# Products of a symmetric matrix: two terms in the last product, the low half of h through the whole matrix, and a finer mixed preparation

## What was changed

In `project` the high half of h still goes through the high and low halves of U. Its low half now goes through the high half of the whole G, all sixteen blocks: below the diagonal the blocks are stored as well, and the diagonal blocks, doubled, lie in unused places of the low half's tile. In `gram` both halves of z meet the high half of h alone. Counted in products of 128 x 256 for each matrix, layer and sample, `project` goes from 30 to 36 and `gram` from 24 to 16. The first low product of `project` now waits for both halves of the low h. The preparation has new steps (`LT`, six fp32 transposes for each of the four matrices; `LW`, their scaled copies on ScalarE), the lists of the head take sample a's first layers in among the steps of the preparation, and the loop bodies have a new order, on TensorE with the cut between one round and the next at another place.

```diff
@@ -33,7 +33,7 @@
 ORDER = {
     "load": {
         "head": """
-            W0C a0X W0M W1M W2M W3M b0X W4M W5M W6M W7M A0X B0X""",
+            W0C W0M a0X W1M W2M W3M b0X W4M W5M W6M W7M A0X B0X""",
...
@@ -41,84 +41,84 @@
     },
     "pe": {
         "head": """
-            W0AD W0MR W0SQ0 W0SQ1 W0SQ2 W0SQ3 W1MR W1SQ0 W1SQ1 W1SQ2 W1SQ3 W2MR W2TU W3PR0 W3PR1 W3PR2 W3PR3
-            W3MR W4SQ0 W4SQ1 W4SQ2 W4SQ3 W4MR W5SQ0 W5SQ1 W5SQ2 W5SQ3 a0QA W5MR W6TU W7PR0 W7PR1 W7PR2 W7PR3
-            a0AH0 a0AH1 W6MR a0QK a0AT0 a0AT1 a0AT2 a0AT3 a0OT b0QA b0AH0 b0AH1 a1T b0QK a1G0 a1G1 a1L0 a1L1
...
+            W0AD W0MR W0SQ0 W0SQ1 W0SQ2 W0SQ3 W1SQ0 W1MR W1SQ1 W0LT a0QA W1SQ2 W1SQ3 W2TU a0AH0 W3PR0 a0AH1 W2MR
+            W3PR1 W3PR2 W3PR3 a0QK W1LT W4SQ0 W3MR W4SQ1 W4SQ2 a0AT0 W4SQ3 W5SQ0 W4MR a0AT1 a0AT2 a0AT3 W4LT
+            W5SQ1 W5SQ2 W5SQ3 W6TU a0OT W5MR W7PR0 W7PR1 a1T W7PR2 W7PR3 W5LT a1G0 W6MR a1G1 a1L0 a1L1 a1GG a1GL
+            a1TG a1V0 a1TL b0QA a1RL b0AH0 b0AH1 a1V1 a1KT a1V2 a1V3 b0QK a1Y0 a1Y1 b0AT0 a2S b0AT1 b0AT2 a3T
...
         "loop": """
-            A0QA A0AH0 A0AH1 b1T A0QK b1G0 b1G1 b1L0 a3T b1L1 a3G0 a3G1 a3L0 a3L1 a3GG a3GL b1GG a3TG a3V0 a3TL
-            a3RL b1GL b1TG a3V1 b1V0 b1TL b1RL b1V1 a3KT a3V2 a3V3 b1KT b1V2 b1V3 a3Y0 a3Y1 b1Y0 b1Y1 A0AT0
-            A0AT1 A0AT2 A0AT3 B0QA A0OT b2S B0AH0 B0AH1 A1T A1G0 B0QK A1G1 A1L0 b3T A1L1 b3G0 b3G1 b3L0 b3L1
-            b3GG b3GL A1GG b3TG b3V0 b3TL b3RL A1GL A1TG b3V1 A1V0 A1TL A1RL A1V1 b3KT b3V2 b3V3 A1KT A1V2 A1V3
-            b3Y0 b3Y1 A1Y0 A1Y1 B0AT0 B0AT1 B0AT2 B0AT3 B0OT A2S""",
+            a1Y0 a1Y1 b0AT0 b0AT1 b0AT2 b0AT3 A0QA b0OT A0AH0 A0AH1 a2S b1T A0QK b1G0 b1G1 b1L0 b1L1 a3T b1GG
+            a3G0 a3G1 a3L0 a3L1 a3GG a3GL a3TG b1GL a3V0 a3TL a3RL b1TG b1V0 b1TL b1RL b1V1 a3V1 a3KT a3V2 a3V3
+            b1KT b1V2 b1V3 a3Y0 a3Y1 b1Y0 b1Y1 A0AT0 A0AT1 A0AT2 A0AT3 B0QA A0OT B0AH0 B0AH1 b2S A1T B0QK A1G0
+            A1G1 A1L0 b3T A1L1 b3G0 b3G1 b3L0 b3L1 b3GG b3GL b3TG A1GG A1GL b3V0 b3TL b3RL A1TG A1V0 A1TL A1RL
+            A1V1 b3V1 b3KT b3V2 b3V3 A1KT A1V2 A1V3 b3Y0 b3Y1""",
...
     "dve": {
         "loop": """
-            A0BS0 A0BS1 a1Y0 a1Y1 A0ST a2BS0 a2BS1 a2ST A0N a2N b0RS b0OM0 b0OM1 a2H0 a2H1 A0H0 b0X0 b0X1 A0H1
-            b1BS0 b1BS1 b1ST a2S0 A0QM b1N A0AH0 A0AH1 b1T0 a2S1 a3BS0 a3BS1 b1T1 a3ST A0Q a3N a3T0 B0BS0 A0E0
-            a3T1 A0E1 a3G0 a3G1 B0BS1 a3L0 B0ST A0E2 b1G0 a3L1 B0N a3DG b1G1 b1L0 b1L1 A0E3 a3DL b1DG a3RW a3RL
...
-            A1T0 B0AH1 b3BS0 A1T1 b3BS1 b3ST B0Q b3N b3T0 b3T1 B0E0 B0E1 A1G0 b3G0 b3G1 B0E2 A1G1 b3L0 b3L1 b3DG
...
+            A0BS0 A0BS1 a1Y0 A0ST a1Y1 a2BS0 A0N a2BS1 A0H0 A0H1 a2ST b0RS b0OM0 b0OM1 a2N a2H0 b0X0 b0X1 b1BS0
+            b1BS1 b1ST a2H1 A0QM b1N A0AH0 A0AH1 b1T0 b1T1 A0Q B0BS0 a2S0 a2S1 a3BS0 B0BS1 B0ST a3BS1 a3ST b1G0
+            b1G1 a3N a3T0 a3T1 A0E0 A0E1 B0N a3G0 a3G1 b1L0 b1L1 b1DG a3L0 a3L1 a3DG A0E2 A0E3 a3DL b1DL a3RW
...
+            A1T1 b2S0 b2S1 b3BS0 b3BS1 b3ST B0Q b3N b3T0 b3T1 b3G0 B0E0 B0E1 B0E2 A1G0 A1G1 b3G1 A1L0 b3L0 b3L1
...
@@ -404,6 +404,15 @@
             JOBS += [(wl, "square", f"lang{layer}"), (wg, "square", f"grav{layer}"), (wo, "keep", None),
                      (wv, "multiply", f"vo{layer}")]
 
+        SQUARES = [k for k, (_, how, _) in enumerate(JOBS) if how == "square"]
+        low_ps = one("low_ps")
+        low_done = one("low_done")
+        w_low = one("w_low")
+
+        LOWER = (((1, 0), (3, P)), ((2, 0),))
+
+        DIAG = [(et + 1, slice(et * P, (et + 1) * P)) for et in range(DT - 1)] + [(DT - 1, slice(0, P))]
+
         def splits(k):
 
             return DT * sum(how != "keep" for _, how, _ in JOBS[:k])
@@ -569,17 +578,27 @@
                     if first and half == 0 and layer == 3 and not (isinstance(j, int) and j == PAIRS - 1):
 
                         pe.wait_ge(uv_done[s], uv_done.at(j + 1, 1))
+                    if first and half == 0 and not later(j):
+                        pe.wait_ge(w_lo, splits(2 + 2 * layer - 2))
+                        pe.wait_ge(w_low, 2 + 2 * li)
                     w = weight[which, layer]
                     for part, ready in enumerate((hTh_done, hTl_done)):
                         if first:
                             pe.wait_ge(ready[s], ready.at(j, 2 * li + half + 1))
+                            if part == 1 and half == 0:
+                                pe.wait_ge(ready[s], ready.at(j, 2 * li + 2))
                         for e in (0, 1):
                             et = 2 * half + e
+                            cols = slice(et * P, (et + 1) * P)
+                            if part == 0:
+                                blocks = [(w[a][:, dt, cols], dt) for dt in range(et + 1) for a in (0, 1)]
+                            else:
+                                blocks = [(w[0][:, dt, cols] if dt != et else w[1][:, DIAG[et][0], DIAG[et][1]], dt)
+                                          for dt in range(DT)]
                             to = bank[s][(2 if which == "grav" else 0) + half][:, e * C:(e + 1) * C]
-                            left = lambda a, dt: w[a][:, dt, et * P:(et + 1) * P]
-                            right = lambda b, dt: hT[s][b][:, dt, :]
-                            mm = multiply(to, left, right, terms(et + 1, "right")[part],
-                                          start=part == 0 and e == 0, stop=part == 1, shared=True)
+                            for n, (block, dt) in enumerate(blocks):
+                                mm = pe.matmul(to, block, hT[s][part][:, dt, :], start=part == 0 and e == 0 and n == 0,
+                                               stop=part == 1 and n == DT - 1, skip_group_check=True)
                     mm.then_inc(z_ps[s], 1)
                 return step
 
@@ -595,15 +614,14 @@
 
                         pe.wait_ge(zlo_done[s], zlo_done.at(j, 4 * li + 2))
                     pe.wait_ge(zh_done[s], zh_done.at(j, 4 * li + k))
-                    hi, lo = terms(DT, "left")
-                    for part, sums in enumerate((hi, lo)):
+                    for part in range(2):
                         if part == 1:
                             pe.wait_ge(zlo_done[s], zlo_done.at(j, 4 * li + k))
                         for nt in range(CT):
-                            left = lambda a, et: u[s][a][:, et, nt * P:(nt + 1) * P]
-                            right = lambda b, et: hT[s][b][:, et, :]
-                            mm = multiply(to[:, nt * C:(nt + 1) * C], left, right, sums,
-                                          start=part == 0 and nt == 0, shared=True)
+                            for et in range(DT):
+                                mm = pe.matmul(to[:, nt * C:(nt + 1) * C], u[s][part][:, et, nt * P:(nt + 1) * P],
+                                               hT[s][0][:, et, :], start=part == 0 and nt == 0 and et == 0,
+                                               stop=False, skip_group_check=True)
                     mm.then_inc(done[s], 1)
                 return step
 
@@ -636,6 +654,8 @@
                 if quarter == 0:
 
                     pe.wait_ge(zlo_done[s], zlo_done.at(j, 4 * (layer // 2) + 4))
+                    if not later(j):
+                        pe.wait_ge(w_lo, splits(2 + 2 * layer))
                 if quarter == 2:
 
                     pe.wait_ge(eg_done[s], eg_done.at(j, layer // 2 + 1))
@@ -703,6 +723,9 @@
                 if k:
 
                     pe.wait_ge(scaled, k)
+                    lowered = sum(set_of(JOBS[q][2]) < k for q in SQUARES)
+                    if lowered:
+                        pe.wait_ge(low_done, 2 * lowered)
                 for i, name in enumerate(SCALE_SETS[k]):
                     m = MATS.index(name)
                     mm = pe.transpose(bank[1][3][:, i * P:(i + 1) * P], abs_max[:, m:m + 1].to_broadcast((P, P)),
@@ -722,6 +745,20 @@
                     mm = pe.matmul(tile_bank(job * DT + dt)[:, 0:(DT - dt) * P], w[:, dt * P:(dt + 1) * P],
                                    w[:, dt * P:N], start=kt == 0, stop=kt == DT - 1)
                 mm.then_inc(tile_ps, 1)
+
+            def lower_turn(s, j, job, n):
+
+                q = SQUARES.index(job)
+                pe.wait_ge(copied, copies(job + 1))
+                pe.wait_ge(scaled, set_of(JOBS[job][2]) + 1)
+                for k, rows in enumerate(LOWER):
+                    if q or k:
+                        pe.wait_ge(low_done, 2 * q + k)
+                    for dt, c0 in rows:
+                        for et in range(dt):
+                            mm = pe.transpose(bank[1][3][:, c0 + et * P:c0 + (et + 1) * P],
+                                              square_f[et // 2][:, et % 2, dt * P:(dt + 1) * P], ident[:])
+                    mm.then_inc(low_ps, 1)
 
             def matrix_turn(s, j, job, n):
                 pe.wait_ge(w_landed[job % 4], 32 * (job // 4 + 1))
@@ -743,7 +780,7 @@
                                    wo_t[kt], start=kt == 0, stop=kt == DT - 1)
```

(110 more changed lines are left out.)

## The program it belongs to

```python
h = jnp.maximum(_layernorm(x, axis=-1), 0.0)
z_l = jnp.einsum('bnd,ed->bne', h, W_lang)
z_g = jnp.einsum('bnd,ed->bne', h, W_grav)
v = jnp.einsum('bnd,ed->bne', h, W_V)
zn = z_l / jnp.maximum(jnp.linalg.norm(z_l, axis=-1, keepdims=True), EPS)
A_l = jnp.maximum(jnp.einsum('bnd,bmd->bnm', zn, zn), 0.0) * not_eye
sq = jnp.sum(z_g * z_g, axis=-1, keepdims=True)
d2 = jnp.maximum(sq + jnp.swapaxes(sq, -1, -2) - 2.0 * jnp.einsum('bnd,bmd->bnm', z_g, z_g), 0.0)
A_g = jnp.exp(-d2 / (2.0 * sigma * sigma)) * not_eye
...
out = jnp.einsum('bnm,bmd->bnd', K, v)   # K mixes the row-normed A_l and A_g under adj
x = x + jnp.einsum('bnd,ed->bne', out, W_O)
```

## The kernel as it stood

| | before |
|---|---|
| time, median of 3 (lowest to highest) | 2038.52 us (2036.6 to 2038.65) |
| profiled execution, time / span | 2036.65 us / 2034.9 us |
| TensorE (PE) busy | 1936.1 us, 95% of the span |
| weight loads (PEld) busy, overlapping PE | 1430.7 us, 70% |
| VectorE (DVE) busy | 1588.7 us, 78% |
| ScalarE (ACT) busy | 953.6 us, 47% |
| chain that ended last | PE 65%, DVE 26%, issue 3%, ACT 3%, POOL 2% |
| mean granted TensorE clock | 0.991 |

### One profiled run, no edit

The page is one execution under the profiler, slowest core; times in us unless marked ns, Lnnn a source line. Parts: engine busy times, 40 slices in busy tenths (PEclk is TensorE's granted clock), DMA queues, the critical chain, the costliest instruction groups (busy, mean ns, idle before and its releaser), DMA issues.

```text
span 2034.9 us, 36910 instructions
## 1 busy us (share of the span) xinstructions
PE 1936.1 (95%) x14764; PEld 1430.7 (70%) x14796; DVE 1588.7 (78%) x4411; ACT 953.6 (47%) x1866; POOL 149.6 (7%) x206
## 2 busy tenths in 40 slices
PE   6879999999999999999999999999999999999987
PEld 3457777777777777777777777777777777777764
...
DMA packets 23739, 44.84 MB, mean 22 GB/s; under 512 B 2704, under 2 KB 2960, under 8 KB 23568
## 3 DMA queue, kind: packets, MB, share of 16 engines
...
...
## 4 chain that ended last, share of the span: by engine, by line
PE 65%; DVE 26%; issue 3%; ACT 3%; POOL 2%; DMA 0%; ACTq 0%; SPq 0%; DVEq 0%; POOLq 0%
PE bank_b L478 20%; PE bank_a L478 19%; PE bank_b L645 7%; PE bank_a L645 7%; DVE stats_a L918 3%; DVE xs_a L1095 2%; DVE xs_b L1095 2%; DVE stats_b L918 2%; PE bank_b L722 2%; PE bank_b L741 2%; DVE t_ln_b L942 2%; DVE t_ln_a L942 1%; PE bank_a L620 1%; PE bank_b L620 1%; POOL rstd_a L1226 1%
## 5 line engine op out<-in xcount | busy, mean ns | idle before, releaser
L645 PE MATMUL bank_b<-w_vo_h,hT_b 128*128 128x512 f16 x512 | 169.1, 381 | 0.0
L645 PE MATMUL bank_a<-w_vo_h,hT_a 128*128 128x512 f16 x512 | 167.9, 379 | 0.0
L478 PE MATMUL bank_a<-hT_a,w_grav_h 128*128 128x256 f16 x640 | 113.4, 273 | 6.6 <-ACT hT_a L810 6.6
L478 PE MATMUL bank_b<-hT_b,w_grav_h 128*128 128x256 f16 x640 | 112.7, 275 | 1.9 <-ACT hT_b L810 1.5
L478 PE MATMUL bank_b<-hT_b,w_lang_h 128*128 128x256 f16 x640 | 112.6, 273 | 0.0
L478 PE MATMUL bank_a<-hT_a,w_lang_h 128*128 128x256 f16 x640 | 112.3, 273 | 0.0
L645 PE MATMUL bank_b<-w_vo_l,hT_b 128*128 128x512 f16 x256 | 97.8, 382 | 0.0
L645 PE MATMUL bank_a<-w_vo_l,hT_a 128*128 128x512 f16 x256 | 97.0, 379 | 0.0
L478 PE MATMUL bank_a<-hT_a,zg_a 128*128 128x256 f16 x768 | 89.1, 273 | 0.0
L478 PE MATMUL bank_b<-hT_b,zg_b 128*128 128x256 f16 x768 | 89.1, 273 | 0.0
L478 PE MATMUL bank_a<-hT_a,zl_a 128*128 128x256 f16 x768 | 89.1, 273 | 0.0
...
## 6 DMA issues: line engine op xcount, KB each, us to landing
...
```

The costliest lines, as they stand in the source:

```text
L478: mm = pe.matmul(to, left(a, t), right(b, t), start=start and n == 0, stop=stop and n == len(sums) - 1, skip_group_check=shared)
L645: mm = pe.matmul(bank[s][1 + half][:], hT[s][a][:, dt, half * P:(half + 1) * P], w[b][:, dt, :], start=dt == 0 and a == b, stop=dt == DT - ...
```

## Measured

The edit saved 2.9% of the run time.

The kernel takes 1978.1 us (1977.41 to 1978.73, four runs) against 2037.56 us before (with a fourth run; the 2038.52 us ahead of the prediction are the median of three), a ratio of 0.971 (0.9696 to 0.9723), so 59.5 us less. The profiled execution took 1978.65 us, its span 1976.9 us.

A forecast was written before the change was run, and what follows sets the result against it. The prediction took TensorE to bound the kernel, busy 1567 of 1600 us between 250 and 1850 us. It summed 2038.5 - 27.9 - 10 + 3.3 = 2003 us and took 2004 us, range 1988 to 2023 us.

The forecast's parts named there:

- The count of products: In project and gram: 54 products become 52 per matrix, layer and sample; 256 fewer at 0.109 us save 27.9 us.
- The step that failed: In the preparation: sample a's steps fill TensorE idle time, saving 10 us, against 3.3 us for 24 new fp32 transposes.
- about half: In the preparation: the estimated share filled of TensorE's 20.8 us idle in the second and third 50 us, 10 us.
- the new transposes: In the preparation: 24 added fp32 transposes, eight taking 1.11 us, cost 3.3 us.
- its base, 2038.5 us: Whole kernel before the change: the time from which the forecast's savings were subtracted, 2038.5 us.
- The granted clock of 0.87 to 0.89: In the preparation's second and third 50 us: TensorE's granted clock, quoted beside the idle time, with no term in the sum.
- The slow rival: At the first low products: waiting one DVE operation in each of 64 layer passes costs 44 us, about 2048 us; slower 0.04.
- the 0.31 us: At the first low products before the change: TensorE stood 0.31 us for the second low half of h.
- that condition: On TensorE: what leaves its stream leaves the time, as long as the new order opens no new waits.

## Review

### Why the forecast had the direction and missed the size

**The main cause.** The kernel became 59.5 us faster by two things that add up. The head (the preparation mixed with the first samples' steps) brings about 24.5 us: put alone into the kernel of before it gave 2012.06 us. The rest, 2012.06 - 1978.1 = 34 us, comes with the new products and the loop and tail lists made for them: 256 products fewer at 0.109 us are 27.9 us, and some 6 us are shorter waits. (24.5 and 34 make 58.5: the first is set against runs in which the kernel before took 2036.61 us, the whole against 2037.56.)

**The count of products was right.** The forecast took two products fewer for each matrix, layer and sample, 27.9 us. A round of the loop, two samples, fell by 2.27 us from 117.78, of which 1.74 us are its sixteen products. With 1024 products put back into `gram` alone the kernel took 112.5 us more, 0.110 us each. The Trainium skill, "TensorE: Matmul & The Clock Gate", section "Wait — 56ns, not 53.3ns?", gives N / 2.4 GHz and about 2.5 ns from one start to the next, by which an estimate for 256 columns is 109 ns. The trace agrees with 0.109 us.

**The step that failed is the head.** The forecast put its net at 6.7 us: 10 us for "about half" of 20.8 us of idle time, less 3.3 us for the new transposes. It measured 24.5 us. These 17.8 us are most of the 26 between forecast and time; some 6 are the loop's shorter waits, which the sum put at nothing, and about 2 its base, 2038.5 us, against 2036.61 in the runs beside the head alone. (The sum itself comes to 2003.9 us, where it says 2003.) In the head two things were mis-sized.

- The idle time was read from 50 to 150 us alone. Up to the first store, at 222.9 us, TensorE idled for 44.9 us, and 18.9 us of that went, nearly twice the estimate. About 10 of the 44.9 us, the wait for the first transfer, stay in both kernels; of the other 34.7 us 18.7 went. So the share of about half held, and the stretch it was taken of was too short. The preparation is a chain (product, copy, largest value, scale, split) in which each engine waits for the others; sample a's first steps need only its first part. The Trainium skill, "Perfetto Trace Analysis", section "Optimization Strategy", advises interleaving stretches with different limits; the head alone agrees, with its 24.5 us.
- The granted clock of 0.87 to 0.89 was quoted but given no price. TensorE's busy time up to the first store fell by 7.3 us, although it runs more instructions there; the 96 fp32 instructions of 128x512 that both kernels run there took 47.1 us in place of 55.3. That the clock has such a price is shown by the kernel of before with nothing but useless transposes in its waits: it was 8.3 us faster, the granted clock of that stretch went from 0.93 to 0.98, and four fp32 products behind a wait took 1.98 us in place of 3.65. The Trainium skill says in "TensorE: Matmul & The Clock Gate", section "What's actually happening", that half rate is the clock's idle state and activity lifts it; this run agrees.

**The slow rival was real, and the lists decided it.** The forecast named a wait for the second low half of h, put 44 us on it, and gave it little chance since the new VectorE list keeps both halves together. With the new products under the old lists that wait alone was 57 us and the kernel took 2123.04 us. Under the new lists it is 1.8 us. The forecast also read too much from the trace of the kernel before: the 0.31 us that it took for TensorE's wait there are the weight load's idle time, and TensorE lost 0.19 us.

**What the forecast did not see** is that the new lists don't pay alone either. With the old products they gave 2038.29 us, no change: the head's gain was there, and 28 us more of waits took it back (34 against 5.6 us), at the step in which TensorE turns (transposes) what VectorE's layer norm gives. They went when `project` had its 36 products, even with `gram` left at 24, where the time was above the kernel after by just the count of products (2090.65 us, one run). The products that moved from `gram` to `project` fill the time in which VectorE norms the other sample. The forecast let what leaves TensorE's stream leave the time as long as the new order opens no new waits; that condition held only for the new lists and the new products together.

The 6 us beyond the count lie in the rounds: thirteen of them gained 29.5 us, 6.9 more than their 208 products cost. Behind the fifteenth of the sixteen stores of sample a the two kernels take 163.6 and 163.7 us, so the tail gained nothing, not even for its fewer products. Which moves in the lists shortened which wait stays open; these were not separated.
